# A two-layer interaction tower with a dense head: a small product spread over all partitions and moved by DMA, other orders of gathers, sums and the first loads, and multiplications of zeros at the start

### Which function is being tuned?

```python
e = stack([tbl_f[ids[:, f]] for f in range(32)], axis=1)      # 1024 x 32 x 64, fp32
def cin_layer(h, x0, W, b):                                    # all products h_i * x0_m, times W
    z = einsum('bhd,bmd->bhmd', h, x0).reshape(bsz, H * M, d)
    return relu(einsum('bcd,oc->bod', z, W) + b[None, :, None])
out0 = cin_layer(e, e, W0, b0)                                 # 128 rows
direct0, hidden = out0[:, 64:], out0[:, :64]
direct1 = cin_layer(hidden, e, W1, b1)                         # 128 rows
z = concatenate([direct0, direct1], axis=1).sum(axis=-1)       # 1024 x 192
h = concatenate([z, dense_ctx], axis=1)
h = maximum(h @ W_top1 + b_top1, 0)
h = maximum(h @ W_top2 + b_top2, 0)
y = h @ W_top3
```

### What does the change do?

- The two inputs of the far products of two blocks are loaded as 128 partitions x 128 columns (`far_x`), not 32 x 512. GpSimd forms the product on that shape, ScalarE rounds it once (`far_high`, before: three copies into the stack), GpSimd takes the low part (`far_low`), and three DMAs on SyncE's queue put low, high and high as 32 x 512 rows into one of now two halves of `far_stack`. TensorE waits for these DMAs. The work for block t + 2 is done in block t, between the low parts.
- The two gathers of a block stand behind its first and its third low part.
- The direct rows of layer 0 of two blocks are put on partitions 0 to 63 and 64 to 127 of one tile and summed by one instruction over 128 partitions x 512 elements; two ScalarE copies put the sums in place after the last block.
- At the start the 1 MB of `w1` is loaded after the first features and the first far inputs, and its split follows the first products. `relu0_direct(0, 0)` and `copy_base(1, 1)` are placed later.
- TensorE does five multiplications of zeros before its first real one, after the first store of features.
- The Python side orders the far weights to match. TensorE's loop has four blocks to a round instead of two.

```diff
@@ -77,14 +77,19 @@
         emb = sb("emb", [P, 4, 2 * D])
         feat = sb("feat", [P, 2, RT, N])
         prod0 = sb("prod0", [P, Z0 // 2, 2, N])
-        far_x = sb("far_x", [Q, 2, N])
-        far = sb("far", [Q, N])
-        far_stack = sb("far_stack", [STACK, N], fp32r)
+
+        far_x = sb("far_x", [P, 2, N // 4])
+        far = sb("far", [P, N // 4])
+        far_high = sb("far_high", [P, N // 4], fp32r)
+        far_low = sb("far_low", [P, N // 4], fp32r)
+        far_stack = sb("far_stack", [STACK, 2, N], fp32r)
         prod1 = sb("prod1", [P, 2, N])
         full = sb("full", [P, NPOOL, 2, N])
         high = sb("high", [P, NSP, 2, N], fp32r)
         low = sb("low", [P, NSP, 2, N], fp32r)
-        direct0 = sb("direct0", [P, 4, N])
+
+        direct0 = sb("direct0", [P, 2, N])
+        sums0 = sb("sums0", [P, B // 2])
         direct1 = sb("direct1", [P, 4, N])
         top_a = sb("top_a", [P, B])
         top_b = sb("top_b", [P, B])
...
@@ -226,17 +233,28 @@
 
             def load_far(slot):
 
-                for half in range(2):
-                    src = bass.AP(scratch, (2 * slot * F + half * Q // 2) * N,
-                                  [[N, Q // 2], [2 * F * N, 2], [1, N]])
-                    sp.dma_start(far_x[:, half, :], src).then_inc(far_loaded, 16)
+                for u in range(2):
+                    src = bass.AP(scratch, 2 * (slot + u) * F * N, [[P, P // 2], [Q // 2 * N, 2], [1, P]])
+                    sp.dma_start(far_x[P // 2 * u:P // 2 * u + P // 2, :, :], src).then_inc(far_loaded, 16)
+
+            def move_far(slot):
+
+                stack = far_stack[:, slot // 2, :].bitcast(fp32)
+                sp.dma_start(stack[0:Q, :], far_low[:, :].bitcast(fp32)).then_inc(far_moved, 16)
+                for r in (1, 2):
+                    sp.dma_start(stack[Q * r:Q * r + Q, :], far_high[:, :].bitcast(fp32)).then_inc(far_moved, 16)
 
             sp.wait_ge(x_stored, 32)
             load_features(0, 0)
             load_features(0, 1)
             sp.wait_ge(x_stored, 64)
             load_far(0)
-            for part in range(2, len(LOADS)):
+            load_features(0, 2)
+            sp.dma_start(w1_sb, w1).then_inc(w1_loaded, 16)
+            sp.dma_start(w1_plain_sb[:, :, :], w1_plain).then_inc(w1_plain_loaded, 16)
+            sp.wait_ge(far_split, 2)
+            move_far(0)
+            for part in range(3, len(LOADS)):
                 load_features(0, part)
             for part in range(len(LOADS)):
                 load_features(1, part)
@@ -252,12 +270,16 @@
             def step(t, s):
 
 
+
                 wait(sp, x_stored, 32 * min(t + 4, T) if known(t) else 32 * (t + 4))
                 load_features((s + 2) % 4, 0)
                 if s % 2 == 0:
                     if known(t) and t == 0:
                         sp.wait_ge(far_made, 2)
                     load_far((s + 2) % 4)
+                else:
+                    wait(sp, far_split, t + 3)
+                    move_far((s + 1) % 4)
                 wait_product(sp, t, 4)
                 load_features((s + 2) % 4, 1)
                 wait_product(sp, t, 5)
@@ -287,12 +309,11 @@
                 nc.gpsimd.tensor_tensor(low[:, j, :, :], full[:, BY_POOL.index(i), :, :],
                                         high[:, j, :, :].bitcast(fp32), op=ALU.subtract).then_inc(low_by_pool, 1)
 
-            def gather(slot, rows):
-
-                for u in range(2):
-                    nc.gpsimd.indirect_dma_start(emb[:, slot, u * D:u * D + D], None, table,
-                                                 bass.IndirectOffsetOnAxis(ap=rows[:, u:u + 1], axis=0))\
-                        .then_inc(gathered[slot], 16)
+            def gather(slot, u, rows):
+
+                nc.gpsimd.indirect_dma_start(emb[:, slot, u * D:u * D + D], None, table,
+                                             bass.IndirectOffsetOnAxis(ap=rows[:, u:u + 1], axis=0))\
+                    .then_inc(gathered[slot], 16)
 
             def far_product(t):
 
@@ -300,10 +321,11 @@
                 wait(pool, far_split, t)
                 nc.gpsimd.tensor_tensor(far[:, :], far_x[:, 0, :], far_x[:, 1, :], op=ALU.mult).then_inc(far_made, 2)
 
-            def far_low(t):
+            def far_low_part(t):
                 wait(pool, far_rounded, t + 2)
-                nc.gpsimd.tensor_tensor(far_stack[0:Q, :], far[0:Q, :],
-                                        far_stack[0:Q, :].bitcast(fp32), op=ALU.subtract).then_inc(far_split, 2)
+                wait(pool, far_moved, 24 * t)
+                nc.gpsimd.tensor_tensor(far_low[:, :], far[:, :], far_high[:, :].bitcast(fp32), op=ALU.subtract)\
+                    .then_inc(far_split, 2)
 
             def pick_rows(g, par):
                 nc.gpsimd.tensor_copy(rows_now[:, par, :], rows_sb[:, bass.ds(g * 2 * GROUP, 2 * GROUP)])\
@@ -313,37 +335,36 @@
                 for c in range(GROUP):
                     t = g * GROUP + c
                     more = not (known(t) and t + AHEAD >= T)
-                    far_too = c % 2 == 1 and not (known(t) and t == T - 1)
-                    if far_too:
-                        far_product(t + 1)
+                    far_too = c % 2 == 0 and not (known(t) and t == T - 2)
                     for n, i in enumerate(BY_POOL):
                         if c == 2 and n == 2 and not (known(g) and g == G - 1):
 
                             pick_rows(g + 1, 1 - par)
                             wait(pool, rows_picked, g + 1)
                         low_part(t, i)
-                        if n == 0 and far_too:
-                            far_low(t + 1)
-                        if n == 2 and more:
+                        if n == 1 and far_too:
+                            far_product(t + 2)
+                        if n == 3 and far_too:
+                            far_low_part(t + 2)
+                        if n in (0, 2) and more:
 
                             col = 2 * ((c + AHEAD) % GROUP)
                             if known(t):
                                 rows = rows_sb[:, 2 * (t + AHEAD):2 * (t + AHEAD) + 2]
                             else:
                                 rows = rows_now[:, par if c + AHEAD < GROUP else 1 - par, col:col + 2]
-                            gather((c + AHEAD) % 4, rows)
+                            gather((c + AHEAD) % 4, n // 2, rows)
 
             pool.wait_ge(rows_ready, 1)
-            for t in range(2):
-                gather(t, rows_sb[:, 2 * t:2 * t + 2])
-            nc.gpsimd.memset(far_stack[:, :].bitcast(fp32), 1.0).then_inc(ones_set, 1)
-            for t in range(2, 4):
-                gather(t, rows_sb[:, 2 * t:2 * t + 2])
-            for t in range(4, AHEAD):
-                pool.wait_ge(x_stored, 32 * (t - 3))
-                gather(t - 4, rows_sb[:, 2 * t:2 * t + 2])
+            for t in range(AHEAD):
+                if t >= 4:
+                    pool.wait_ge(x_stored, 32 * (t - 3))
+                for u in range(2):
+                    gather(t % 4, u, rows_sb[:, 2 * t:2 * t + 2])
+                if t == 1:
+                    nc.gpsimd.memset(far_stack[:, :, :].bitcast(fp32), 1.0).then_inc(ones_set, 1)
             far_product(0)
-            far_low(0)
+            far_low_part(0)
             group(0, 0)
             group(1, 1)
             with pool.Fori(1, G // 2 - 1) as pair:
@@ -384,12 +405,9 @@
             def round_far(t):
 
                 wait(act, far_made, t + 2)
-                wait(act, out0_ready, t)
-                if known(t) and t == 0:
-                    act.wait_ge(ones_set, 1)
-                for r in range(3):
-                    last = nc.scalar.activation(far_stack[Q * r:Q * r + Q, :], far[:, :], ACT.Copy)
-                last.then_inc(far_rounded, 2)
+                wait(act, far_split, t)
+                wait(act, far_moved, 24 * t)
+                nc.scalar.activation(far_high[:, :], far[:, :], ACT.Copy).then_inc(far_rounded, 2)
 
             def relu0(t):
                 wait(act, out0_ready, t + 1)
@@ -409,7 +427,8 @@
             def relu0_direct(t, slot):
                 wait(act, out0_ready, t + 1)
                 wait(act, summed0, t - 3)
-                nc.scalar.activation(direct0[HID:P, slot, :], out0[HID:P, :], ACT.Relu).then_inc(direct0_ready, 1)
+                rows = slice(HID * (slot % 2), HID * (slot % 2) + HID)
+                nc.scalar.activation(direct0[rows, slot // 2, :], out0[HID:P, :], ACT.Relu).then_inc(direct0_ready, 1)
 
             def relu1(t, slot):
                 wait(act, split_used, NSP * (t + 1))
@@ -419,32 +438,31 @@
 
             store_x(0, 0)
             store_x(1, 1)
+            act.wait_ge(w0_summed, 2)
+            nc.scalar.activation(w0_stack[:, :, :], w0_far_sb[:, 0, :, :], ACT.Copy).then_inc(w0_stack_rounded, 1)
+            copy_base(0, 0)
+            store_x(2, 2)
+            store_x(3, 3)
+            round_far(0)
             act.wait_ge(w1_loaded, 16)
```

(93 more changed lines are left out.)

### What does the profiler show before the change?

One profiled execution on the slowest core, in us unless ns is written; L12 is line 12 of the kernel. 1 busy time (PEld: TensorE's weight loads), 2 busy tenths in 40 slices (PEclk: granted clock), 3 DMA queues, 4 the chain that ended last, 5 costly groups with the idle time before them and its releaser, 6 DMA issues.

```text
span 2038.8 us, 32138 instructions
## 1 busy us (share of the span) xinstructions
PE 1987.7 (97%) x7128; PEld 1341.4 (66%) x7128; DVE 1924.7 (94%) x1684; ACT 1674.2 (82%) x2272; POOL 1916.6 (94%) x1036
## 2 busy tenths in 40 slices
PE   4999999999999999999999999999999999999999
PEld 2666666666666666666666666666666666666666
DVE  5999999999999999999999999999999999999994
ACT  4888888888888888888888888888888888888885
POOL 6999999999999999999999999999999999999982
PEclk9999999999999999999999999999999999999999
DMA  8666566556656656656665665666566566566550
GB/s 231 172 176 177 156 174 178 162 166 181 168 156 180 175 156 178 172 165 167 176 172 159 175 179 157 173 179 164 163 181 171 154 181 175 157 175 176 163 139 1
DMA packets 237619, 339.52 MB, mean 167 GB/s; under 512 B 47855, under 2 KB 81007, under 8 KB 237458
## 3 DMA queue, kind: packets, MB, share of 16 engines
q1 hardware_dynamic: 192530, 314.02, 55.3%
q10 hardware_dynamic: 36864, 16.79, 3.1%
q0 software_dynamic: 8192, 8.40, 2.3%
HBM read 322.25 MB, written 16.78 MB: 166 GB/s over the span
## 4 chain that ended last, share of the span: by engine, by line
PE 36%; POOL 31%; issue 22%; ACT 6%; DVE 2%; DMA 1%; SPq 1%; POOLq 0%; ACTq 0%; DVEq 0%
POOL low L287 20%; PE out L620 9%; PE out L644 7%; POOL emb L293 7%; PE out L635 6%; PE out L637 6%; PE out L651 5%; ACT high L382 4%; POOL far L301 2%; POOL far_stack L305 2%; DVE full L519 1%; ACT hid L405 1%; SPq L225 1%; PE out L626 1%; ACT direct L412 1%
## 5 line engine op out<-in xcount | busy, mean ns | idle before, releaser
L287 POOL TENSOR_TENSOR low<-full,high 128x1024 fp32r<-128x1024 f32 x640 | 1515.8, 2394 | 18.2 <-ACT high L382 14.4
L519 DVE TENSOR_TENSOR full<-hid,feat 128x1024 f32<-128x1024 f32 x640 | 767.8, 1216 | 13.8 <-ACT hid L398 7.3
L635 PE MATMUL out<-high,w_high 128*128 128x512 f32 x1792 | 761.4, 425 | 4.8 <-ACT high L382 4.8
L382 ACT ACTIVATE high<-full 128x1024 fp32r<-128x1024 f32 x640 | 667.5, 1052 | 107.2 <-DVE full L519 104.1
L637 PE MATMUL out<-high,w_low 128*128 128x512 f32 x1792 | 707.7, 395 | 0.0
L644 PE MATMUL out<-low,w_high 128*128 128x512 f32 x1792 | 617.6, 426 | 21.5 <-POOL low L287 21.5
L620 PE MATMUL out<-prod,w_sb 128*128 128x512 f32 x1024 | 484.7, 596 | 22.4 <-DVE prod L504 22.4
L644 PEld LDWEIGHTS out<-low,w_high 128*128 128x128 f32 x1792 | 333.5, 189 | 195.7 <-issue 77.3
L635 PEld LDWEIGHTS out<-high,w_high 128*128 128x128 f32 x1792 | 338.3, 189 | 109.8 <-issue 23.3
L637 PEld LDWEIGHTS out<-high,w_low 128*128 128x128 f32 x1792 | 338.3, 189 | 103.9 <-issue 30.6
L529 DVE TENSOR_TENSOR low<-full_ps,high 128x1024 fp32r<-128x1024 f32 x256 | 312.1, 1219 | 52.2 <-ACT high L382 48.5
(11 more groups left out here) (72 smaller groups left out, 890.7 us busy)
## 6 DMA issues: line engine op xcount, KB each, us to landing
feat<-features_by_row SPq DMA_DIRECT2D x2304, 128.0 KB, 3.4
features_by_row<-emb ACTq DMA_DIRECT2D x256, 64.0 KB
far_x<-features_by_row SPq DMA_DIRECT2D x128, 64.0 KB, 2.8
emb<-in_table_dram,rows_sb POOLq DMA_INDIRECT x128, 4.3
emb<-in_table_dram,rows_now POOLq DMA_INDIRECT x128, 4.3
full<-in_w_dram SPq DMA_DIRECT2D x1, 1024.0 KB, 8.4
wt_sb<-in_wt_dram SPq DMA_DIRECT2D x1, 512.0 KB, 4.7
w_sb<-in_w_fwd_dram SPq DMA_DIRECT2D x1, 256.0 KB
```

Source lines behind the costliest of these rows:

```text
L287: nc.gpsimd.tensor_tensor(low[:, j, :, :], full[:, BY_POOL.index(i), :, :], high[:, j, :, :].bitcast(fp32), op=ALU.subtract).then_inc(low_ ...
L382: nc.scalar.activation(high[:, j, :, :], src, ACT.Copy).then_inc(high_ready, 1)
L519: nc.vector.tensor_tensor(full[:, n, :, :], hidden, partners, op=ALU.mult).then_inc(full_ready, 1)
L635: nc.tensor.matmul(out1[par][:, :], w1_high[:, j, half, :], high[:, j, half, :], start=(i == 0 and half == 0), stop=False)
```

### How fast was the old version?

| | |
|---|---|
| time, median of 3 | 2039.59 us (2039.55 to 2041.06) |
| the profiled execution | 2040.63 us, span 2038.8 us, granted clock 0.998 |
| busy over the span | TensorE 1987.7 us (97%), VectorE 1924.7 (94%), GpSimd 1916.6 (94%), ScalarE 1674.2 (82%) |
| 200 to 1800 us | TensorE busy 1581.9, GpSimd 1549.5, VectorE 1548.5, ScalarE 1340.4 of 1600 us |
| 25 to 50 us | TensorE busy 20.2 of 25 us, granted clock 0.86 |
| the 49 us from 1990 us on | TensorE busy 46.5, VectorE 20.0, ScalarE 25.6, GpSimd 14.3 |

### What was expected?

TensorE and GpSimd were taken to bound the steady stretch together, TensorE alone after the change. 2039.6 - 21.5 (steady) + 1.5 (start) = 2019.6 us; predicted 2019.5 us, 2013 to 2029 eight times in ten.

### Did it help?

Faster: a run takes 1.3% less time than it did.

The changed kernel took 2012.47 us (median of 4, 2009.74 to 2014.84) against 2039.57 us before: a ratio of 0.9865, with a 95% interval of 0.9848 to 0.9882. The execution in the profile is the slowest of the four, 2014.84 us with a span (first to last instruction) of 2013.0 us; the spans of the others are 2007.9 to 2011.4 us.

A forecast was written before the change was run, and what follows sets the result against it.

The forecast's parts named there:

- the steady term: Steady stretch: less far work on GpSimd ends TensorE's waits, 0.35 us in each of 62 pairs of blocks, 21.5 us gained.
- The second term: Start: w1 lands later, its seven roundings precede the first ReLU, layer 1 begins 2 to 3 us later; net 1.5 us lost.
- The multiplications of zeros at the start: Block 0's layer 0: the zeros may give a faster clock, worth about 1 us, but TensorE idles again before layer 1.
- TensorE alone bounds the steady stretch afterwards: Steady stretch: with GpSimd's far work cut by twice 0.85 us in two blocks, TensorE is the bound alone.
- The shorter sum on VectorE: Steady stretch: claimed to earn nothing more, since TensorE alone is then the bound.
- the single rounding: Steady stretch, on ScalarE: claimed to earn nothing more, since TensorE alone is then the bound.
- The moves into the stack: Before each far matmul: issued about 10 us ahead, which should cover three issues and a landing.
- The rival by which TensorE waits 1 us in every pair: Steady stretch: SyncE delays moves and feature loads, adding 62 us, 2082 us in all; slower was given 0.06.
- The tail: End of the kernel: claimed to hardly change.

### Why was the prediction right in its direction and too small?

The direction and its reason were right. GpSimd's work on the small "far" products held up TensorE in every pair of blocks, and the change takes most of it away: the two instructions on 32 partitions x 512 columns took 2.54 us together, and those on 128 x 128, the same number of elements, take 0.93 us. With this part of the change alone, in the old kernel, two blocks took 30.29 us against 30.90 us before, exactly as with the whole change. That is the main cause of the 27.1 us: 36.4 us gained over 123 blocks, of which the start gave 10.6 us back in the profiled execution, the slowest of four (at the medians, 36.4 - 27.1 leaves an estimated 9.3 us). "GPSIMD Engine Reference" of the Trainium skill, section "2. Architecture", gives the engine 8 cores of 16 lanes, each core on its own partitions. By that 32 partitions would use a quarter of it, and the estimate is a factor of 4. The trace agrees in kind: 1.27 us fell to 0.46 us, a factor of 2.7.

The step that failed is the size of the steady term, the price of a stall. The prediction took the idle time that the profile puts down to GpSimd, 18.1 us in 52 waits, as what a stall costs: 0.35 us for a pair of blocks, 21.5 us in all. Measured between the far matmuls (TensorE has one in each block), a pair lost 0.61 us, 36.4 us in all. In a single stall 0.33 us were told as idle, and the work behind it came 0.59 us later: a matmul's record (0.39 us) outlasts the distance at which the next one starts (0.23 us) and covers 0.16 us of the wait, and the second matmul after the wait was 0.10 us late itself. Over all 52 waits 31.4 us were lost for the 18.1 us told as idle, 0.61 us for each pair of blocks. "Perfetto Trace Analysis" of the Trainium skill says in its opening note that, for judging how close a kernel is to its roofline, matmul busy time is a bad metric, "because matmuls are pipelined". The trace agrees: the same 6767 matmuls were 1878.5 us busy with the stalls in and 1863.0 us without. That the distances would have told it before the change is the lesson: 15.15 us from one far matmul to the next in every second block, 15.75 us on average in the others.

The second term failed the other way. The start was to lose 1.5 us net, by a late w1 (the 1 MB of layer 1's weights) and its roundings, with layer 1 beginning 2 to 3 us later. Layer 1 began 0.8 us later, and the start lost 10.6 us in the profiled execution, 8.5 us of them between the far matmuls of blocks 1 and 2: GpSimd's order now has the far product of block 2 in the middle of block 0, its inputs stood in SyncE's queue behind some 1.3 MB of loads for the dense head and landed 9.6 us after their issue, GpSimd stood for 8.55 us, TensorE for 6.32 us, and the granted clock was at half for 6.9 us, from inside that wait on. These loads stood in front before the change too; then GpSimd asked for the inputs 4.9 us after they had landed. With the loads for the head issued after the fourth block, the ratio to the kernel before fell from 0.9865 to 0.9827; with the far product moved behind the fourth low part in block 0 alone, it fell to 0.983. Either removes 7 to 8 us. With w1 loaded early again it was 0.9854, no difference that can be told, although layer 1 began 3 us earlier in the trace. The prediction had looked at the order only for the steady stretch. The gain was 14.9 us larger than forecast and the loss 9.1 us, so the forecast came as near as it did partly because the two errors cancelled, which is luck.

The smaller points:

- The multiplications of zeros at the start were to give about 1 us. Without them the ratio was 0.9858, against 0.9865 with them: nothing shown. Block 0's first products ran at full clock behind the zeros, its second ones at half.
- TensorE alone bounds the steady stretch afterwards, as forecast: it waits for nothing, and each block takes 15.15 us. The shorter sum on VectorE earns nothing beside that, since two blocks take 30.29 us with and without it; the single rounding was not tried apart. In the kernel before, the shorter sums and the separated gathers alone were not quite worthless: they gave a ratio of 0.9968.
- The moves into the stack come in time, as forecast: issued 9.7 us ahead of their matmul. The rival by which TensorE waits 1 us in every pair did not come true. It waited once, 2.1 us, for block 0's moves, a cost at the start that the prediction did not have. It was 3.9 us with the far product later in block 0, 3.8 us without the zeros, and nothing with the head's loads later.
- The tail did not change: 51.9 us from the last far matmul to the end, both times.

Not settled is how much of the start's loss is usual. The four executions of the changed kernel spread over 5.1 us, those of the kernel before over 1.9 us, and the landing of block 2's far inputs differed from trace to trace: 9.6 us after the issue in the changed kernel, 4.7 us without the zeros, with the same loads in front, and 5.5 us in the kernel before. So how much of the 9.6 us is due to the loads in front stays open; what is shown is that moving those loads, or the product, takes the loss away.

### What carries over to other kernels?

Take the price of a TensorE stall from the distance between matmuls of the same line in stretches with and without the stall, not from the idle time in the profile: here 0.33 us idle were 0.59 us lost. When work moves earlier in an engine's order, look at the first blocks too: there the inputs share a queue with the one-time loads, and an engine that works in order holds everything behind the late one. In this kernel it paid to put the loads that are wanted only at the end behind those of the first blocks, and to spread small elementwise work on GpSimd over all partitions.

### What was unexpected of the hardware?

On GpSimd 16384 elements took 1.27 us as 32 x 512 and 0.46 us as 128 x 128; 128 x 1024 took 2.40 us. In these three the columns set the time, at about 2.2 ns each with some 0.15 us on top.

A second indirect gather right behind the first one started 0.30 us after its end, one behind a low part 0.16 us.

TensorE's clock fell back to half near the end of a wait of 4.86 us in spite of 6.5 us of multiplications of zeros and 1.95 us of products ahead of it, and again 3.7 us into the 6.32 us wait in block 0, where it had been at full clock for 10.2 us:

```profile
24.10:27.50 3.40, 2.86 (x4) 1.18 (x4) 0.49 (x1) 0.00 (x0) 0.00 (x0) 0.51 0.95 234
...
31.00:41.20 10.20, 5.09 (x9) 2.67 (x9) 6.78 (x6) 7.31 (x11) 4.24 (x3) 0.50 1.08 244
41.20:51.40 10.20, 6.55 (x24) 4.15 (x22) 9.26 (x9) 5.25 (x6) 1.65 (x2) 1.00 1.07 238
51.40:58.30 6.90, 4.24 (x10) 3.37 (x11) 4.09 (x4) 6.38 (x10) 6.73 (x6) 0.51 0.92 225
```

These are stretches of the changed kernel, each with its length, the busy time of TensorE, its weight loads, VectorE, ScalarE and GpSimd (with counts), and then TensorE's granted clock, the DMA share and GB/s; a granted clock of 0.50 is 1.2 GHz and 1.00 is 2.4 GHz.
